# Sharing the copies of expert weights between GpSimd and DVE: two tiles each, in place of one and three

## Chip, core and metric

The kernel runs on one core of a Trainium2 chip. The metric is the device time of one launch in microseconds, lower is better; the runs are those of one program on the same inputs.

## What is computed

The input holds 8 sequences of 512 tokens with 128 features. The tokens are normalised, and two branches read the normalised tokens: an attention with 16 heads and a bias by relative position, and a mixture of experts, in which each token goes to 3 of 31 experts and all tokens to one shared one. Both are added to the input.

```
x = L0_attn_hidden_states            # (8, 512, 128)
xn = _layernorm(x, axis=-1)
x = x + attention(xn) + experts(xn)

# experts, for each of the 31 with its weights (128 x 128 each) and the gate g of each token
h = _gelu(x @ W1 + B1)
acc = acc + g[..., None] * (h @ W2 + B2)
```

## The kernel before

One program does the whole layer, with its order written out by hand for each engine; engines meet through semaphores. It computes the attention of two sequences first and routes the tokens beside it: each token's row is scattered by GpSimd's DMAs into a list of slots in which every expert owns whole tiles of 128 slots. Then comes the stage that the change touches, the expert groups. After it the attention of the other six sequences follows, with the experts' results gathered and added by GpSimd.

The stage works on 128 tiles of slots in 32 groups of 4 (GROUP). All 31 experts' weights (W1, W2 and the bias, 257 columns in all) lie in SBUF as `experts`. Which expert a tile belongs to is known only at run time, in `expert_of`. So the four experts' weights of a group are copied into `we`, a ring of three groups (W_RING), from which the matmuls read at fixed addresses. For that, an engine loads the expert's number from `expert_of` into a register and copies 128 x 257 words from a place that the register gives. Before, DVE copies the first three tiles of a group (lines 713 to 718) and GpSimd the last one (lines 416 to 419).

For a group g the loop of each engine does this:

- SP loads the slots' rows into `xg`, a ring of three (line 344).
- TensorE turns the tiles of group g (line 1249), does the hidden matmuls of group g-1 (line 1258) and the output matmuls of group g-2 (line 1266). The hidden matmuls wait for `we_ready` from DVE and `last_we_ready` from GpSimd, among others.
- DVE copies weights of group g and then the outputs of group g-2 from PSUM into `ye` (line 723).
- GpSimd copies its part of the weights of group g, and does nothing else in this stage.
- ScalarE copies the turned tiles out of PSUM (line 965), applies the gelu to group g-1 (line 971), and issues the store of the outputs of group g-2 (line 977).

Both copies wait for `ye_projected`: a place of the ring is free once the output matmuls of three groups before are done. The first three groups find the ring empty.

Of the kernel before, what the change touches and what calls it, by code (L numbers as in the profile page):

```python
# [30 lines left out]
E, TOP, INTER = 31, 3, 128  # L31
SLOTS = 128
GROUP = S // SLOTS
GROUPS = -(-((B * S * TOP + E * (SLOTS - 1)) // SLOTS) // GROUP)
ETILES = GROUPS * GROUP
XG_RING, W_RING, YE_RING = 3, 3, 3
LAG = 2
WCOLS = 2 * P + 1
LATE_EXPERTS = 10
RING_EXPERTS = 7  # L40
# [9 lines left out]
def attention_moe(nc, x, Wq, Wk, Wv, Wo, table, ws1, bs1, ws2, bs2, expert_rows, Be2, Wr, br, onehot, out):  # L50
    ctx = ExitStack()
    with ctx:
        def sb(name, shape, dt=F32):
            return ctx.enter_context(nc.sbuf_tensor(name, shape, dt))

        def sem(name):
            return ctx.enter_context(nc.semaphore(name))
# [28 lines left out]
        expert_of = sb("expert_of", [1, ETILES], I32)  # L86
# [45 lines left out]
        def xn_tile(t):  # L132
            return xn_half[t * 2 // NT][:, t % (NT // 2), :]
# [31 lines left out]

        experts = arena[:, 0:E * WCOLS].rearrange("p (e w) -> p e w", w=WCOLS)
        before = 4 * QT * S
        after = before + W_RING * GROUP * WCOLS
        assert E * WCOLS <= before and (RING + 1) * S <= LATE_EXPERTS * WCOLS <= 8 * S and RING_EXPERTS * WCOLS <= RING * S
        we = arena[:, before:after].rearrange("p (s t w) -> p s t w", s=W_RING, t=GROUP)  # L170
# [48 lines left out]
        experts_loaded, we_ready, last_we_ready = sem("experts_loaded"), sem("we_ready"), sem("last_we_ready")  # L219
# [5 lines left out]
        def cnt(n):  # L225

            return n + FREE
# [123 lines left out]
        def _(pool):  # L351
            g = nc.gpsimd
# [62 lines left out]

            for n in range(GROUPS):
                pool.wait_ge(ye_projected, cnt(n - W_RING + 1))
                e = pool.value_load(expert_of[0:1, n * GROUP + GROUP - 1:(n + 1) * GROUP], min_val=0, max_val=E - 1)
                g.tensor_copy(we[:, n % W_RING, GROUP - 1, :], experts[:, bass.ds(e, 1), :].rearrange("p a w -> p (a w)")).then_inc(last_we_ready, 1)
            for s in range(YE_RING):  # L420
                pool.wait_ge(ye_stored[s], dma(len(range(s, GROUPS, YE_RING))))

# [43 lines left out]
        def _(dve):  # L466
            w = nc.vector
# [63 lines left out]
            def copy_values(i, j, other_bank=None):  # L531
                _, bank_no, t, half = V_PLAN[j]
                bank_no = bank_no if other_bank is None else other_bank
                dve.wait_ge(v_projected, cnt(V_COUNT * i + j + 1))
                dve.wait_ge(attended, cnt(2 * HP * i - (0 if half else HP)))
                w.tensor_copy(v[half][:, t, :], proj_bank[bank_no][:, :]).then_inc(v_ready, 1)  # L536
# [120 lines left out]
            def attend(i, early, first, last):  # L657
                next_values = not last and not (early and not first)
                for m in range(SCORES):
# [14 lines left out]
                    if first and not early and m in (0, 1):  # L674
                        copy_outputs(GROUPS - LAG + m)
                    if first and not early and m in (1, 2):
# [35 lines left out]

            def copy_weights(g):
                dve.wait_ge(ye_projected, cnt(g - W_RING + 1))
                _, numbers = nc.values_load_multi_w_load_instructions(expert_of[0:1, g * GROUP:(g + 1) * GROUP - 1], engines=[mybir.EngineType.DVE], min_val=0, max_val=E - 1)
                for t, e in enumerate(numbers):
                    last = w.tensor_copy(we[:, g % W_RING, t, :], experts[:, bass.ds(e, 1), :].rearrange("p a w -> p (a w)"))
                last.then_inc(we_ready, 1)

            def copy_outputs(g):  # L720
                dve.wait_ge(ye_projected, cnt(g + 1))
                dve.wait_ge(ye_stored[g % YE_RING], dma(g // YE_RING))
                w.tensor_copy(ye[:, g % YE_RING, :], bank[4 + g % 2][:, :]).then_inc(ye_ready, 1)

            def close_phase(i, early):
                invert(HP * (i + 1) - 1, 1)
                spread_out(HP * (i + 1) - 1, 1)
                if early:
                    low_queries(HP * (i + 1) + 1, 1)
                    for a in range(2):  # L730
                        double_queries(HP * (i + 1) + 1, 1, a)
                context(HP * (i + 1) - 1, 1)
                if early:
                    dve.wait_ge(experts_loaded, 48)
                    dve.wait_ge(map_ready, 1)
                    copy_weights(0)
                sum_output(i)
                if early:
                    copy_weights(1)
                finish(i, early)  # L740


            for group in GROUPED:
                for c in group:
                    dve.wait_ge(x_loaded[c], 16)
                    for t in range(c * QT, (c + 1) * QT):
                        last = w.bn_stats(stats[:, t, :], x_all[:, t, :])
                    settle(last)
                    for t in range(c * QT, (c + 1) * QT):
                        last = w.bn_aggr(mv[:, t, :], stats[:, t, :])  # L750
# [11 lines left out]
            for c in BY_DVE:  # L762
                for t in range(c * QT, (c + 1) * QT):
                    last = w.tensor_scalar(xn_tile(t), x_all[:, t, :], f["rstd"][:, t:t + 1], f["shift"][:, t:t + 1], ALU.mult, ALU.add)
# [23 lines left out]
            close_phase(EARLY - 1, True)  # L788
            for g in range(LAG, GROUPS):
                copy_weights(g)  # L790
                copy_outputs(g - LAG)
            dve.wait_ge(last_we_ready, cnt(GROUPS))
# [7 lines left out]
        def _(act):  # L800
# [83 lines left out]
            def exp_table():  # L884
                a_.activation(f_scratch, f_scratch, ACT.Exp)
# [76 lines left out]
            def copy_turned(g):  # L962
                act.wait_ge(xe_turned, cnt(g + 1))
                act.wait_ge(he_projected, cnt(g - 1))
                a_.copy(xgT[g % 2], bank[g % 2][:, :]).then_inc(xe_ready, 1)

            def activate(g):
                act.wait_ge(he_projected, cnt(g + 1))
                act.wait_ge(ye_projected, cnt(g - 1))
                for t in range(GROUP):  # L970
                    last = a_.activation(heT[:, g % 2, t * SLOTS:(t + 1) * SLOTS], bank[2 + g % 2][:, t * SLOTS:(t + 1) * SLOTS],
                                         ACT.Gelu, bias=we[:, g % W_RING, t, 2 * P:2 * P + 1])
                last.then_inc(he_ready, 1)

            def store_group(g):
                act.wait_ge(ye_ready, cnt(g + 1))
                act.dma_start(expert_dram[g * S:(g + 1) * S, :].rearrange("(a p) d -> p a d", p=P),
                              ye[:, g % YE_RING, :].rearrange("p (a d) -> p a d", d=D)).then_inc(ye_stored[g % YE_RING], 16)
# [3 lines left out]
            activate(0)  # L982
            for g in range(LAG, GROUPS):
                copy_turned(g)
                activate(g - 1)
                store_group(g - LAG)
            activate(GROUPS - 1)
            exp_table()
            store_group(GROUPS - LAG)
            attend(EARLY, True, False)  # L990
# [8 lines left out]
        def _(pe):  # L999
# [72 lines left out]
            def project_values(i, j, queries, shared, keys_, other_bank=None):  # L1072
                _, bank_no, t, half = V_PLAN[j]
                bank_no = bank_no if other_bank is None else other_bank
                pe.wait_ge(v_ready, cnt(V_COUNT * i + j))
                if bank_no == 0:
                    pe.wait_ge(q_low_ready, cnt(queries))
                    pe.wait_ge(shares_ready, cnt(shared))
                else:
                    pe.wait_ge(k_ready, cnt(2 * keys_))  # L1080
                product(proj_bank[bank_no][:, :], lambda x: xnT[:, x, t * P:(t + 1) * P],
                        lambda x: wv[:, x, half * S:(half + 1) * S]).then_inc(v_projected, 1)
# [268 lines left out]
```

## Time and profile before

| | us |
|---|---|
| median of 3 runs | 1151.44 |
| the runs | 1148.74, 1151.47, 1151.44 |
| the profiled execution's own time | 1149.53 |
| its span, first to last instruction | 1147.9 |

| engine | busy us | share of the span |
|---|---|---|
| TensorE, matmuls (PE) | 1093.5 | 95% |
| TensorE, weight loads (PEld) | 785.8 | 68% |
| DVE | 866.6 | 75% |
| ScalarE (ACT) | 876.3 | 76% |
| GpSimd (POOL) | 306.9 | 27% |

The shares are means over stages. The expert groups lie between 325.9 and 400.1 us of the span. Busy time leaves out loads into registers and the arithmetic on them, so an engine that is "idle" before a copy may be working on the copy's address. Matmuls overlap, and their ends are modelled; the spacing of their starts is the safer reading.

### The profile page before, as it was taken

How to read it: one execution, taken by the hardware profiler on the slowest of the kernel's cores; microseconds unless marked ns; L12 is line 12 of the kernel's file. 1: busy time of each engine (PE TensorE's matmuls, PEld its weight loads, DVE VectorE, ACT ScalarE, POOL GpSimd, SP SyncE). 2: the span in 40 equal slices, each digit the busy share in tenths (PEclk: the TensorE clock that was granted, in tenths of full speed). 3: DMA queues.
4: the chain of work that ended last, by engine and by line, in shares of the span. 5: the costliest groups of instructions: out<-in, count | busy, mean ns of one | idle time of the engine just before them, and what ended most of it. 6: DMA issues, size and time to landing. Idle time of an engine off the chain costs nothing.

```text
span 1147.9 us, 22538 instructions
## 1 busy us (share of the span) xinstructions
PE 1093.5 (95%) x6997; PEld 785.8 (68%) x6997; DVE 866.6 (75%) x2705; ACT 876.3 (76%) x2033; POOL 306.9 (27%) x342
## 2 busy tenths in 40 slices
PE   5879999999899999989999999999999999999997
PEld 2566666777679977656776767666776777677764
DVE  6688997777755588877877777778777777778773
ACT  4866877788856688777887878877887778887884
POOL 2200047777011166770610042002400070002000
PEclk9999999999999999999999999999999999999999
DMA  7690002214167721110200010000100020000000
GB/s 224 225 413 23 1 29 68 89 65 157 42 179 218 212 72 54 47 51 8 67 10 1 1 54 25 1 1 24 54 1 1 21 57 1 1 1 22 1 1 10
DMA packets 67698, 72.71 MB, mean 63 GB/s; under 512 B 6465, under 2 KB 55392, under 8 KB 67456
## 3 DMA queue, kind: packets, MB, share of 16 engines
q1 hardware_dynamic: 38000, 37.68, 10.0%
q0 software_dynamic: 8224, 19.41, 5.7%
q10 hardware_dynamic: 21360, 14.21, 4.0%
q8 instruction: 59, 0.97, 0.3%
q14 instruction: 55, 0.45, 0.1%
HBM read 41.34 MB, written 29.93 MB: 62 GB/s over the span
## 4 chain that ended last, share of the span: by engine, by line
PE 85%; DVE 6%; issue 4%; DMA 2%; ACT 2%; SPq 0%; DVEq 0%; ACTq 0%
PE bank L1109 20%; PE bank L1089 19%; PE bank L1180 9%; PE bank L1179 9%; PE bank L1120 6%; PE bank L1012 4%; PE bank L1014 4%; PE bank L1013 3%; PE bank L1258 3%; PE bank L1266 2%; PE bank L1096 2%; DVE ctxT L513 2%; PE bank L1249 1%; DMA shared_outputs<-arena 1%; PE bank L1119 1%
## 5 line engine op out<-in xcount | busy, mean ns | idle before, releaser
L848 ACT ACTIVATE arena<-arena,zmin 128x512 f32<-128x512 f32 x512 | 371.4, 725 | 140.5 <-DVE zmin L669 135.3
L669 DVE CUSTOM_DVE_ANT_0 arena<-bank,strip 128x512 f32<-128x512 f32 x512 | 350.7, 688 | 105.8 <-issue 95.1
L823 ACT COPY arena<-bank 128x512 f32<-128x512 f32 x512 | 294.4, 576 | 64.9 <-PE bank L1089 58.2
L1089 PE MATMUL bank<-mirror,arena 128*128 128x128 f32 x2048 | 315.1, 277 | 13.0 <-ACT arena L823 12.9
L1089 PEld LDWEIGHTS bank<-mirror,arena 128*128 128x128 f32 x2048 | 241.2, 140 | 121.7 <-ACT arena L848 40.3
L1179 PE MATMUL bank<-keys,q_high 128*128 128x512 f32 x512 | 247.4, 483 | 4.7 <-DVE zmin L669 3.1
L1109 PE MATMUL bank<-arena 128*64 128x256 f32 x2048 | 248.8, 385 | 1.3 <-DVE arena L536 1.3
L1109 PEld LDWEIGHTS bank<-arena 128*64 128x64 f32 x2048 | 136.0, 136 | 103.8 <-issue 42.0
L1180 PE MATMUL bank<-keys,q_low 128*128 128x512 f32 x512 | 202.7, 396 | 0.0
L441 POOL TENSOR_TENSOR xin_rest<-xr,xin_rest 128x512 f32<-128x512 f32 x8 | 10.2, 1281 | 414.2 <-DVE o L529 414.2
L1179 PEld LDWEIGHTS bank<-keys,q_high 128*128 128x128 f32 x512 | 96.9, 189 | 29.9 <-issue 20.8
L1180 PEld LDWEIGHTS bank<-keys,q_low 128*128 128x128 f32 x512 | 97.5, 190 | 22.4 <-issue 14.1
L437 POOL DMA_INDIRECT picked<-expert_outputs,slot_b x96 | 93.2, 971 | 34.0 <-issue 29.2
L848 ACT ACTIVATION_READ_ACCUMULATOR arena<-arena,zmin 128x1 f32 x512 | 97.8, 191 | 0.0
L497 DVE TENSOR_TENSOR keys<-bank,keys 64x512 fp32r<-64x512 f32 x128 | 88.1, 688 | 12.2 <-ACT keys L816 8.5
L485 DVE SCALAR_TENSOR_TENSOR q_low<-bank,q_own 64x512 fp32r<-64x512 f32 x128 | 87.8, 686 | 3.7 <-ACT q_own L811 2.8
L668 DVE MEMSET zmin<- 128x1 f32 x512 | 30.2, 59 | 68.5 <-PE bank L1180 63.4
L816 ACT CAST keys<-bank 64x512 fp32r<-64x512 f32 x128 | 74.5, 582 | 1.6
L1120 PE MATMUL bank<-ctxT,wo 128*128 128x512 f32 x128 | 69.7, 627 | 3.3 <-DVE ctxT L513 1.8
L403 POOL DMA_INDIRECT expert_slots<-xr,slot_of x48 | 47.8, 997 | 82.8 <-DVE slot_of L598 68.4
L493 DVE CAST q_high<-q_own 64x512 fp32r<-64x512 f32 x128 | 59.7, 467 | 1.7
L492 DVE CAST q_high<-q_own 64x512 fp32r<-64x512 f32 x128 | 56.0, 438 | 2.1
(175 smaller groups left out, 1335.6 us busy)
## 6 DMA issues: line engine op xcount, KB each, us to landing
expert_slots<-picked SPq DMA_DIRECT2D x16, 512.0 KB, 13.1
picked<-expert_slots SPq DMA_DIRECT2D x32, 256.0 KB, 3.2
expert_outputs<-arena ACTq DMA_DIRECT2D x32, 256.0 KB, 3.5
strip<-bias_by_position SPq DMA_DIRECT2D x16, 448.0 KB, 7.7
xr<-normalised POOLq DMA_DIRECT2D x12, 256.0 KB, 3.3
arena<-in_expert_rows_dram ACTq DMA_DIRECT2D x1, 2698.5 KB
arena<-_attn_hidden_states_dram SPq DMA_DIRECT2D x8, 256.0 KB, 6.8
normalised<-arena SPq DMA_DIRECT2D x2, 1024.0 KB, 6.5
```

Of the source, the lines that this page charges most:

```text
L437: g.indirect_dma_start(out=picked[:, t, k, :], out_offset=None, in_=expert_dram[:, :], in_offset=bass.IndirectOffsetOnAxis(ap=slot_b[:, t, ...
L485: last = w.scalar_tensor_tensor(reversed_rows(q_low[own, parity, a, :]), tiles(proj_bank[0][own, :]), -SCALE, reversed_rows(q_own[own, :]. ...
L497: w.tensor_tensor(keys[half_of(1 - a), parity, a, :], proj_bank[1][half_of(a), :], keys[half_of(a), parity, a, :].bitcast(F32), ALU.subtra ...
L669: w.tensor_tensor_reduce(out=probs[:, m % RING, :], in0=score_bank[m % 2][:, :], in1=strip[:, u, (QT - 1 - qt) * P:(QT - 1 - qt) * P + S], ...
L816: a_.copy(keys[half_of(a), parity, a, :], proj_bank[1][half_of(a), :]).then_inc(k_high_ready, 1)
L823: a_.copy(pT[:, half % 2, a, :, m % 2 * P:(m % 2 + 1) * P], turn_bank[m % 2][:, :].rearrange("p (k q) -> p k q", k=QT)).then_inc(pT_ready, 1)
L848: a_.activation(tile, tile, ACT.Exp, bias=zmin[:, k:k + 1], scale=-1.0, accum_out=psums[:, parity, qt, a:a + 1]).then_inc(exped, 1)
L1089: last = T.transpose(turn_bank[m % 2][:, kt * P:(kt + 1) * P], probs[:, m % RING, kt * P:(kt + 1) * P], mirror[:, :])
L1109: last = T.matmul(ctx_bank[half_of(a), rows], v[h * 2 // H][:, kt, h % (H // 2) * DH:(h % (H // 2) + 1) * DH], pT[:, part, a, kt, :], star ...
L1120: T.matmul(att_bank[:, :], wo[:, hp, :], ctxT[:, hp % 2, :], start=hp == 0, stop=hp == HP - 1).then_inc(mixed, 1)
L1179: T.matmul(score_bank[m % 2][:, :], q_high[:, parity, a, rows], keys[:, parity, a, :], start=True, stop=False)
L1180: T.matmul(score_bank[m % 2][:, :], q_low[:, parity, a, rows], keys[:, parity, a, :], start=False, stop=True).then_inc(scored, 1)
```

## The change

A constant BY_DVE_TILES = 2 says how many tiles of a group DVE copies; GpSimd copies the rest. DVE's loop loads two numbers and copies two tiles a group in place of three; GpSimd's loop loads and copies two in place of one, each with its own load, and signals behind the second.

```
@@ -35,6 +35,7 @@
+BY_DVE_TILES = 2
@@ -415,8 +416,10 @@
             for n in range(GROUPS):
                 pool.wait_ge(ye_projected, cnt(n - W_RING + 1))
-                e = pool.value_load(expert_of[0:1, n * GROUP + GROUP - 1:(n + 1) * GROUP], min_val=0, max_val=E - 1)
-                g.tensor_copy(we[:, n % W_RING, GROUP - 1, :], experts[:, bass.ds(e, 1), :].rearrange("p a w -> p (a w)")).then_inc(last_we_ready, 1)
+                for t in range(BY_DVE_TILES, GROUP):
+                    e = pool.value_load(expert_of[0:1, n * GROUP + t:n * GROUP + t + 1], min_val=0, max_val=E - 1)
+                    last = g.tensor_copy(we[:, n % W_RING, t, :], experts[:, bass.ds(e, 1), :].rearrange("p a w -> p (a w)"))
+                last.then_inc(last_we_ready, 1)
@@ -712,7 +715,7 @@
             def copy_weights(g):
                 dve.wait_ge(ye_projected, cnt(g - W_RING + 1))
-                _, numbers = nc.values_load_multi_w_load_instructions(expert_of[0:1, g * GROUP:(g + 1) * GROUP - 1], engines=[mybir.EngineType.DVE], min_val=0, max_val=E - 1)
+                _, numbers = nc.values_load_multi_w_load_instructions(expert_of[0:1, g * GROUP:g * GROUP + BY_DVE_TILES], engines=[mybir.EngineType.DVE], min_val=0, max_val=E - 1)
```

In the rows below `arena` holds `experts`, `we` and `ye`, and ISA stands for the instructions on registers. On DVE, one group in the middle of the stage reads so before, from one copy of outputs to the next:

```order
L723 COPY arena<-bank 128x512 [waits ye_stored1,ye_projected]
L715 TENSOR_LOAD expert_of [waits ye_projected]
L715 ISA x6
L717 ISA
L717 COPY arena<-arena 128x257
L717 ISA
L717 COPY arena<-arena 128x257
L717 ISA
L717 COPY arena<-arena 128x257
L723 COPY arena<-bank 128x512 [waits ye_stored2,ye_projected]
```

And so after (the lines of DVE's code have moved down by three):

```order
L726 COPY arena<-bank 128x512 [waits ye_stored1,ye_projected]
L718 TENSOR_LOAD expert_of [waits ye_projected]
L718 ISA x4
L720 ISA
L720 COPY arena<-arena 128x257
L720 ISA
L720 COPY arena<-arena 128x257
L726 COPY arena<-bank 128x512 [waits ye_stored2,ye_projected]
```

One copy and the register work of one number are gone; the load of the numbers and the waits are the same.

On GpSimd the first groups of the stage read so before, one tile to a group:

```order
L418 TENSOR_LOAD expert_of [waits ye_projected]
L418 ISA x2
L419 ISA
L419 COPY arena<-arena 128x257
L418 TENSOR_LOAD expert_of [waits ye_projected]
L418 ISA x2
```

And so after:

```order
L420 TENSOR_LOAD expert_of [waits ye_projected]
L420 ISA x2
L421 ISA
L421 COPY arena<-arena 128x257
L420 TENSOR_LOAD expert_of
L420 ISA x2
L421 ISA
L421 COPY arena<-arena 128x257
```

The second tile of a group has its own load, without a wait of its own, and stands behind the first tile's copy. The rows of TensorE, ScalarE and SP are the same before and after.

## Rows read from the trace of the kernel before

**Rows 1.** The page, part 4: the chain that ended last, by engine.
```profile
PE 85%; DVE 6%; issue 4%; DMA 2%; ACT 2%; SPq 0%; DVEq 0%; ACTq 0%
```
**Rows 2.** Busy time by engine (instructions) in a stretch, granted clock, DMA share, GB/s.
```profile
325.90:400.10 74.20, 72.65 (x613) 68.83 (x613) 40.80 (x125) 49.72 (x154) 11.65 (x29) 1.00 0.73 208
```
**Rows 3.** Timeline, TensorE, 347.2 to 352: start, length, engine, line, operation [idle before].
```profile
349.43 1.06 PE L1258 MATMUL bank<-o,arena 128*128 128x128 f32 x8
...
351.22 0.60 PE L1249 MATMUL bank<-ident,picked 128*128 128x128 f32 x4
351.74 0.46 PE L1258 MATMUL bank<-xin_rest,arena 128*128 128x128 f32 x2
```
**Rows 4.** The chain that ended last, 325 to 402: start, length, piece.
```profile
346.89 0.24 issue
...
351.38 0.44 PE bank L1249 x4
...
395.04 0.43 issue
```
**Rows 5.** Timeline, TensorE, 322 to 331.
```profile
325.91 1.13 PE L1258 MATMUL bank<-o,arena 128*128 128x128 f32 x8 [0.60 <-issue]
...
330.19 1.06 PE L1258 MATMUL bank<-o,arena 128*128 128x128 f32 x8
```
**Rows 6.** Timeline, all engines, 399 to 404.7.
```profile
399.27 0.70 DVE L717 COPY arena<-arena 128x257 f32 x3 [1.05 <-issue]
...
400.07 1.13 PE L1258 MATMUL bank<-xin_rest,arena 128*128 128x128 f32 x8 [0.35 <-issue]
```
**Rows 7.** Timeline, DVE, 355.6 to 361.3.
```profile
358.07 0.70 DVE L717 COPY arena<-arena 128x257 f32 x3 [1.08 <-issue]
...
360.46 0.70 DVE L717 COPY arena<-arena 128x257 f32 x3 [1.10 <-issue]
```
**Rows 8.** Timeline, TensorE, 355.6 to 361.3.
```profile
358.87 1.13 PE L1258 MATMUL bank<-o,arena 128*128 128x128 f32 x8
...
361.26 0.35 PE L1258 MATMUL bank<-xin_rest,arena 128*128 128x128 f32 x1
```
**Rows 9.** Timeline, GpSimd, 347.2 to 361.3.
```profile
349.88 0.40 POOL L419 COPY arena<-arena 128x257 f32 x1 [2.14 <-PE bank L1266]
```
**Rows 10.** Lines 715 and 418, register work: count, least/middle/most ns, first and last start.
```profile
L715 DVEq FUSED_REGOPS  x96: 183/190/206, 323.6 to 398.9; - x96
...
L715 DVEq TENSOR_LOAD <-expert_of x32: 744/900/1425, 322.5 to 397.5; - x32
...
L418 POOLq TENSOR_LOAD <-expert_of x32: 286/464/970, 322.5 to 397.5; - x32
```
**Rows 11.** Timeline, DVE, 347.2 to 352.
```profile
349.19 0.69 DVE L723 COPY arena<-bank 128x512 f32<-128x512 f32 x1
350.93 0.70 DVE L717 COPY arena<-arena 128x257 f32 x3 [1.05 <-issue]
```
**Rows 12.** Timeline, GpSimd, 323 to 329.5.
```profile
324.18 0.40 POOL L419 COPY arena<-arena 128x257 f32 x1 [0.29 <-issue]
324.86 0.40 POOL L419 COPY arena<-arena 128x257 f32 x1 [0.28 <-issue]
```
**Rows 13.** Timeline, DVE, 322 to 368.5.
```profile
324.91 0.91 DVE L717 COPY arena<-arena 128x257 f32 x3 [1.98 <-issue]
...
365.73 0.50 DVE L717 COPY arena<-arena 128x257 f32 x2 [0.21 <-issue]
```
**Rows 14.** Timeline, ScalarE, 355.6 to 361.3; ACTq is its queue issuing a DMA.
```profile
357.02 0.37 ACTq L977 DMA_DIRECT2D expert_outputs<-arena  x1
357.48 0.59 ACT L965 COPY o<-bank 128x512 f32<-128x512 f32 x1 [0.67 <-DVE arena L723]
357.97 1.15 ACT L971 ACTIVATE ctxT<-bank,arena 128x128 f32<-128x128 f32 x4
```
**Rows 15.** Line 344, the loads of tokens: from issue to landing.
```profile
DMA to landing us min/median/max: 2.8/3.2/5.8
```

## Prediction

> **What bounds the kernel now.** The chain that ended last lies on TensorE for 85% of the span [rows 1]. The change touches one stage only, the expert groups from 326 to 400 us, so the question is what ends each group there. TensorE's granted clock is 1.00 in it, and its busy time is 72.65 of 74.20 us [rows 2]. That looks full, but the busy share counts modelled ends; spacings tell more.
>
> TensorE does three things per group: turns four token tiles (line 1249), then the hidden matmuls of the group before (1258), then the output matmuls of the one before that (1266). Where it waits for nothing, 1258 starts at 349.43 and 1249, behind 1258 and 1266, at 351.22 [rows 3]; the turns take 0.44 by the chain [rows 4]. This makes 1.79 + 0.44 = **2.23 us, TensorE's floor for a group**, 0.89 or 0.90 of it for each of 1258 and 1266. The hidden matmuls of group 2 start at 330.19 [rows 5] and those of group 31 at 400.07 [rows 6]: 69.88 us over 29 steps, or **2.41 us a group**. So 0.18 us a group is waiting.
>
> For whom? The three weight copies on DVE begin at 358.07 and 360.46 and take 0.70 each time [rows 7]. They end at 358.77 and 361.16, and the hidden matmuls start at 358.87 and 361.26 [rows 8]: 0.10 later each time. The same 0.10 us stands in 27 of the 32 groups, to the last one (399.27 + 0.70, then 400.07) [rows 6]. GpSimd's one copy, at 349.88 where DVE's first starts at 350.93, is a microsecond earlier [rows 9, 11]. So DVE's copies release TensorE. The profile calls this wait "issue", so no table names it.
>
> Why is DVE late? It is not full (40.80 of 74.20 us busy) [rows 2]. It may start on a group only when the outputs of three groups before are done; then it loads the expert numbers into registers (0.744 us at least, 0.900 in the middle), works through three numbers (0.190 us each and gaps) [rows 10], and copies three tiles. Before its copies it sits idle for 1.08 and 1.10 us [rows 7]. In its best case the outputs are seen at 349.19, where line 723 starts, and the first copy comes at 350.93 [rows 11]: 1.74 us later. The third ends at 351.63, and the hidden matmuls, for which TensorE was free at 351.22 + 0.44 = 351.66, start at 351.74 [rows 3]. Counted from the sight of the outputs, TensorE is free at +2.47 and DVE lets it go at +2.55. With the middling load of 0.900 it is +2.71.
>
> **The change part by part.**
>
> Removed from DVE: one number and one copy a group. A number costs between 0.19 us (the row) and 0.33 us (1.74 less 0.744, over three). I take 0.28: GpSimd, which does one number between two copies, sits idle for 0.28 and 0.29 us there [rows 12]. A copy is worth 0.20 us, since three take 0.70 and two 0.50 [rows 7, 13]. DVE's first copy then comes at 1.74 - 0.28 = +1.46, its second ends at 1.46 + 0.50 = +1.96, and TensorE may go at +2.06, where it is free at +2.47. The cover is 0.41 us.
>
> Added on GpSimd: one load of a number and one copy. When nothing made it wait, its second and third copies started at 324.18 and 324.86 [rows 12], so one more tile costs 0.68 us with its load. Its copy at 349.88 comes 0.69 after 349.19 [rows 9, 11]; the second would start at +1.37 and end at +1.77, and with the same 0.10 TensorE is released at +1.87. GpSimd's cover is 0.60 us, and its turn of 1.77 us fits into 2.23. Behind it stand only its own next loads. No wait is added on any engine, and no other queue's rows change.
>
> New: the two engines' copies now meet. GpSimd's second copy fills +1.37 to +1.77, and DVE's first begins at +1.46. Before, they met only at the start: there DVE's first triple took 0.91 us in place of 0.70 while a GpSimd copy ran at 324.86 [rows 12, 13]. That bounds a meeting between 0 and the 0.40 us of a whole GpSimd copy; I take the row's 0.21. DVE then releases TensorE at +2.27, still 0.20 us ahead; at 0.40 it is +2.46, level with TensorE.
> The Trainium skill (SBUF — State Buffer, "Who interferes with whom") says that DVE, while it runs a copy in a mode that takes both of its ports, and GpSimd shut each other out for the whole instruction. It speaks against this change, and the triple of 0.91 us agrees with it. By the rule alone the meeting costs the rest of the GpSimd copy, +1.77 - 1.46 = 0.31 us, and DVE would still be 0.10 us ahead.
>
> What is late next? ScalarE: its copy starts 0.46 after the issue of a DMA (357.02, 357.48), and its four activations end at 357.97 + 1.15 = 359.12, 1.64 after that [rows 14]: 0.46 + 1.64 = 2.10 us of its own, under 2.23 by a little. The loads of tokens land in 3.2 us, 5.8 at most, against three groups less the turns, 3 x 2.23 - 0.44 = 6.25 [rows 15]; they stay hidden.
>
> **The sum.** The 29 steps from group 2 to 31: 69.88 - 29 x 2.23 = 5.21 us. The start: TensorE stands 0.60 us before its first hidden matmuls at 325.91 [rows 5], and groups 0 to 2 take 330.19 - 325.91 = 4.28 against some 4.0 of its own work (two floors less one round of outputs, and 0.44 for line 1125: 4.46 - 0.89 + 0.44); of these 0.9 us I take less than half, 0.4, because GpSimd now copies six tiles in a row there beside DVE. Against it stand the irregular stalls. The chain has four pieces of "issue" ahead of the hidden matmuls in these steps, from 0.24 to 0.43 us [rows 4], where a copy or a load came late by itself (at 365.73, 0.21 us idle between two copies of one triple [rows 13]). A lateness of 0.3 to 0.5 us is more than the 0.20 of cover, so I leave 0.1, 0.1, 0.2 and 0.3, together 0.7 us. The gain is 5.21 + 0.4 - 0.7 = **4.9 us**, and TensorE's chain carries it to the end, since every later stage starts from it.
>
> The profiled execution took 1149.53 us, so its sum gives 1144.6. The runs shown (1148.74, 1151.44, 1151.47) and this one have their middle at 1150.5, and their median of three lies 1.9 above the profiled one. I predict from the middle: 1150.5 - 4.9 = **1145.6 us**.
>
> **The rivals.**
>
> *The meeting costs more.* If DVE waits for a whole GpSimd copy (0.40) and its load stays at 0.900 rather than 0.744, it lets TensorE go at 2.46 + 0.16 = +2.62, 0.15 late. The loop hidden matmuls of group n, outputs of n-1, load for n+2 spans two groups, so 0.07 us a group comes back, 29 x 0.07 = 2.0 us: a gain of 2.9, 1147.6 us. For it: the ranges do overlap. Against: a DVE that is ahead is idle when the outputs come, and in such cases (349.19) the load was the short one.
>
> *GpSimd becomes the bound, and the kernel is slower.* If the second load can't overlap the first copy once the queue runs in step with TensorE, a tile costs the whole way from outputs to copy's end, 0.69 + 0.40 = 1.09 us, or 1.27 with its load at 0.464 in place of 0.286 [rows 10]; two take 2.54. From 2.41 us a group on, this is slower than now: 29 x (2.54 - 2.41) = 3.8 us, 1154.3. Against it speak the two copies 0.68 us apart.
>
> *Another wait holds the group at 2.41.* ScalarE's turn has a margin of only 0.1 us and also waits for DVE's line 723. If it, or the attention that follows, keeps the old pace, the time is 1150.5.
>
> **How the numbers follow.** Forecast 0.68, dearer meeting 0.15, another wait 0.11, GpSimd as the bound 0.06. About 0.3%, 3.45 us, is what a measurement of this kernel can tell from no change. Faster by more: nearly all of the forecast (0.66) and half of the dearer meeting (0.08), 0.74. Within it: the rest of these and the third rival, 0.20. Slower: 0.06. The forecast's gain lies between 3.5 and 6.0 us (no start gain and stalls of 1.7, or all of it and no stalls); with most of the spread of the runs this is 1143.0 to 1147.6, and the dearer meeting carries the upper end to 1148.2.
>
> **What would show it.** After the change the hidden matmuls should start 2.23 us apart, without the 0.10 us behind DVE's copies; GpSimd's copies should come in pairs some 0.7 us apart; DVE's pair should begin about 1.5 to 1.7 us after line 723's start and be at most 0.4 longer than 0.50. The stage from group 2 to 31 should last about 65.4 us. If the hidden matmuls follow a GpSimd copy by 0.10 us, the second rival holds; if they follow DVE's pair, the first; if ScalarE's copy is last, the third. A later stage that is longer than before by what this one lost would overturn the last step.

## The result, and the profile after

The changed kernel takes 1146.11 us (median of five runs, 1143.61 to 1146.25), the kernel before 1149.80 in its five. The ratio is 0.9957, with an interval of 0.9940 to 0.9973: **faster by 0.43%**. In a later comparison the ratio was 0.9957 again, [0.9942, 0.9972]. The predicted 1145.6 us is 0.5 from the measured time, in part by luck: the medians lie 3.7 us apart, where a gain of 4.9 was forecast, and the prediction started from 1150.5, 0.7 above the kernel before in its five runs. The wait that it named is the one that the traces show; two of its prices did not come out, and the experiments show which.

The profiled execution took 1146.25 us, its span 1144.6. Lines behind 419 have moved: 1249, 1258 and 1266 are now 1252, 1261 and 1269; 715, 717 and 723 are 718, 720 and 726. First the page's part 4, the chain by engine, as [rows 1]:

```profile
PE 85%; DVE 6%; issue 3%; DMA 2%; ACT 2%; SPq 0%; DVEq 0%; ACTq 0%
```

The "issue" share fell from 4 to 3%. The busy times in the stage, as [rows 2], then a stretch far ahead of it, needed below:

```profile
327.20:396.70 69.50, 69.17 (x614) 68.28 (x613) 41.88 (x94) 49.77 (x154) 25.52 (x62) 1.00 0.80 225
...
60.00:90.00 30.00, 26.86 (x159) 19.75 (x158) 23.71 (x88) 18.40 (x43) 3.41 (x6) 0.87 0.95 376
```

TensorE is busy for 69.17 of 69.50 us. Its timeline, in four places:

```profile
324.22 1.09 PE L1252 MATMUL bank<-ident,picked 128*128 128x128 f32 x8
...
327.25 1.05 PE L1261 MATMUL bank<-o,arena 128*128 128x128 f32 x8
...
331.69 1.06 PE L1261 MATMUL bank<-o,arena 128*128 128x128 f32 x8
...
338.36 1.06 PE L1261 MATMUL bank<-xin_rest,arena 128*128 128x128 f32 x8
339.25 1.06 PE L1269 MATMUL bank<-arena,ctxT 128*128 128x128 f32 x8
340.15 0.60 PE L1252 MATMUL bank<-ident,picked 128*128 128x128 f32 x4
340.58 1.06 PE L1261 MATMUL bank<-o,arena 128*128 128x128 f32 x8
...
396.62 1.13 PE L1261 MATMUL bank<-xin_rest,arena 128*128 128x128 f32 x8 [0.23 <-DVE arena L720]
```

Hidden matmuls start at 338.36 and 340.58: 2.22 us, TensorE's floor. From group 2 (331.69) to group 31 (396.62) it is **64.93 us**, where it was 69.88; 65.4 was predicted. Ahead of the first hidden matmuls (327.25) the idle 0.60 us of [rows 5] is gone. DVE's timeline, as [rows 7, 11]:

```profile
338.12 0.69 DVE L726 COPY arena<-bank 128x512 f32<-128x512 f32 x1
339.60 0.70 DVE L720 COPY arena<-arena 128x257 f32 x2 [0.79 <-issue]
340.35 0.69 DVE L726 COPY arena<-bank 128x512 f32<-128x512 f32 x1
```

ScalarE's, as [rows 14]:

```profile
339.31 0.59 ACT L968 COPY o<-bank 128x512 f32<-128x512 f32 x1 [0.30 <-issue]
...
341.53 0.59 ACT L968 COPY xin_rest<-bank 128x512 f32<-128x512 f32 x1 [0.59 <-DVE arena L726]
```

GpSimd's, as [rows 9, 12]:

```profile
339.06 0.40 POOL L421 COPY arena<-arena 128x257 f32 x1 [1.11 <-PE bank L1269]
339.72 0.43 POOL L421 COPY arena<-arena 128x257 f32 x1 [0.26 <-issue]
```

The register loads (least/middle/most ns), as [rows 10]:

```profile
L718 DVEq TENSOR_LOAD <-expert_of x32: 526/764/889, 324.6 to 394.2; - x32
...
L420 POOLq TENSOR_LOAD <-expert_of x64: 282/290/662, 324.6 to 395.2; - x64
```

DVE's pair starts 1.48 us behind line 726 and ends at 340.30, GpSimd's pair ends at 340.15, and the hidden matmuls start at 340.58. ScalarE turns in 2.22 us, at TensorE's pace.

**Why the span fell by only 3.3 us.** From the first turns of the stage to the end of the span it was 1147.9 - 322.12 = 825.8 us before and is 1144.6 - 324.22 = 820.4 after: 5.4 less. The other 2.1 us were lost ahead of the stage, where the code is the same. From 60 to 90 us TensorE's granted clock is 0.87 of full speed in the mean (row above). It is 0.50, its lower level (1.2 GHz), from 58 to 64 us, after TensorE had run nothing from 56 to 58. The same stretch of the kernel before has 0.94, with 0.50 from 68 to 70 us, after nothing from 64 to 66:

```profile
60.00:90.00 30.00, 25.96 (x172) 20.15 (x172) 24.99 (x91) 19.75 (x46) 3.43 (x6) 0.94 0.96 381
```

Another execution of the changed kernel, from the later comparison, has 0.94 there, first turns at 322.66 and a span of 1142.8: 820.1 us from the turns on. So this loss belongs to the execution, not to the change. The clock is not shown to be all of it: e3, e6 and e10 below have 0.94 in this stretch too, and their first turns come at 323.4 to 323.9.

### The profile page after: what moved, and what is told of

Its sections match the earlier page's. It is cut to its first block, busy times and chain, and to the rows that moved or that the text cites. A ratio compares the mean times of both kernels' runs of the same rounds, so it can differ in the third digit from the quotient of the medians.

```text
span 1144.6 us, 22570 instructions
## 1 busy us (share of the span) xinstructions
PE 1092.8 (95%) x6997; PEld 786.9 (69%) x6997; DVE 868.4 (76%) x2673; ACT 877.3 (77%) x2033; POOL 319.3 (28%) x374
## 4 chain that ended last, share of the span: by engine, by line
PE 85%; DVE 6%; issue 3%; DMA 2%; ACT 2%; SPq 0%; DVEq 0%; ACTq 0%
PE bank L1112 20%; PE bank L1092 19%; PE bank L1182 9%; PE bank L1183 9%; PE bank L1123 6%; PE bank L1015 4%; PE bank L1017 3%; PE bank L1016 3%; PE bank L1261 3%; PE bank L1269 2%; PE bank L1099 2%; DVE ctxT L516 2%; PE bank L1252 1%; DMA shared_outputs<-arena 1%; PE bank L1122 1%
```

## The experiments

"The stage" is the time from the hidden matmuls of group 2 to those of group 31 in the profiled execution; whole times are set beside the kernel before on the same chip, and one without a spread is a single run. The edits are to the changed kernel unless said otherwise.

**What bounded the kernel before.** The prediction let DVE start on a group when the outputs of three groups before are done. Rows that it did not use show whether DVE waited for them. The first is from DVE's timeline:

```profile
351.55 0.68 DVE L723 COPY arena<-bank 128x512 f32<-128x512 f32 x1
```

From TensorE's, one group earlier and this one:

```profile
347.13 1.13 PE L1258 MATMUL bank<-xin_rest,arena 128*128 128x128 f32 x8 [0.24 <-issue]
348.10 1.06 PE L1266 MATMUL bank<-arena,ctxT 128*128 128x128 f32 x8
...
350.32 1.06 PE L1266 MATMUL bank<-arena,ctxT 128*128 128x128 f32 x8
```

And the register loads between 351.3 and 352.5 us, with their first and last start:

```profile
L418 POOLq TENSOR_LOAD <-expert_of x1: 539/539/539, 351.4 to 351.4; - x1
L715 DVEq TENSOR_LOAD <-expert_of x1: 981/981/981, 351.4 to 351.4; - x1
```

The outputs were done at 350.32 + 1.06 = 351.38. DVE copied them at 351.55, as soon as its triple let it (0.62 behind the triple's start, in the middle of 29 groups too). That copy waited for nobody, but it is not what the weights hang on. DVE's load of the next numbers starts at 351.43, 0.05 behind the outputs and ahead of that copy, and GpSimd's at 351.42. The 0.05 stands in 25 of 29 groups: **DVE's register work waits for TensorE's outputs**, and the hidden matmuls wait for DVE's copies.

This makes a loop over two groups: hidden matmuls that waited, the outputs 0.97 behind their start (0.89 where they did not wait), 1.06 until these are done, 0.05 to the load, the way from the load's start to the first copy, the copies, and 0.10 to the hidden matmuls two groups on. In several runs below the group's time is half of this loop and at most 0.05 for irregular stalls (us; middle values of 29 groups, but the mean in the last column):

| kernel | load to copies | copies | half the loop | stage / 29 |
|---|---|---|---|---|
| before | 1.89 | 0.70 | 2.38 | 2.41 |
| e1, a number more | 1.93 | 0.50 | 2.30 | 2.33 |
| e2, a copy more | 1.45 | 0.90 | 2.26 | 2.29 |
| e5, four tiles on DVE | 1.72 | 0.90 | 2.40 | 2.44 |
| e8, before without token loads | 1.73 | 0.70 | 2.30 | 2.35 |
| e10, before with a load of four | 1.81 | 0.70 | 2.34 | 2.37 |
| the changed kernel | 1.47 | 0.70 | 2.18 | 2.24 |

The parts of a closed loop add up to the group's time whoever waits; that the loop binds is shown by the 0.05 and the 0.10. In the changed kernel it is shorter than TensorE's own 2.22, which binds there. By itself DVE would have been faster before, too: in three of the four groups in which the load comes later than the outputs, it starts 0.40 behind the triple's start, so that DVE's own turn is 0.40 + 1.89 = 2.29 us.

**e1_three_numbers: the number comes back, the copy doesn't.**

```
-expert_of[0:1, g * GROUP:g * GROUP + BY_DVE_TILES]
+expert_of[0:1, g * GROUP:g * GROUP + BY_DVE_TILES + 1]
...
-for t, e in enumerate(numbers):
+for t, e in enumerate(numbers[:BY_DVE_TILES]):
```

> From the changed kernel; DVE loads and works through three expert numbers again, but copies two tiles. The result is the same. Stage means from the hidden matmuls of group 2 to those of group 31: 69.88 us before, 64.93 in the changed kernel. Theory (DVE's chain of load, numbers and copies is what let TensorE go late; now TensorE's own 2.22 us a group is the limit): DVE's first copy comes 1.74 us after line 726's start, with the load as slow as in the middle of the changed kernel (0.25 more) 1.99; two copies of 0.50 and 0.10 to the matmuls make +2.34 to +2.59 against TensorE's +2.47. So the number alone gives back between nothing and 0.16 us a group: stage 64.9 to 69.3, and the hidden matmuls follow DVE's pair by 0.10 us where it is over 65.5. Rival (only the copy counts, since the profile calls the register work idle): the stage stays at 64.9 with DVE's release as far ahead as in the changed kernel, 0.17 us.

The stage took 67.57 us, the whole 1146.01 (before 1148.4). DVE's timeline:

```profile
337.66 0.50 DVE L720 COPY arena<-arena 128x257 f32 x2 [1.15 <-issue]
...
340.00 0.50 DVE L720 COPY arena<-arena 128x257 f32 x2 [1.25 <-issue]
```

TensorE's timeline:

```profile
340.60 0.57 PE L1261 MATMUL bank<-xin_rest,arena 128*128 128x128 f32 x3
```

DVE's register loads:

```profile
L718 DVEq TENSOR_LOAD <-expert_of x32: 744/939/1405, 321.4 to 394.4; - x32
```

The hidden matmuls are again 0.10 behind DVE's copies (340.50, 340.60), and the pair is 0.50 long, as it no longer meets GpSimd. One number that no copy uses is worth 67.57 - 64.93 = 2.6 us. The load alone is 744 ns at least for three, 526 for two.

**e2_three_copies: the copy comes back, the number doesn't.** The third copy goes to words that nobody reads.

```
-for t, e in enumerate(numbers):
+for t, e in enumerate([*numbers, numbers[-1]]):
+    to = we[:, g % W_RING, t, :] if t < BY_DVE_TILES else spare[:, g % 2, :]
```

> From the changed kernel; DVE loads two numbers, but copies three tiles, the third one a second time into words that nobody reads. GpSimd still copies two. The result is the same. Theory: DVE's first copy comes about 1.4 us after line 726's start, three copies with one meeting take 0.70 + 0.21, and with 0.10 to the matmuls TensorE is let go at +2.4 to +2.5 against +2.47: the copy alone gives back little, stage 64.9 to 66.5. Rival (DVE's copies, not its numbers, were the late part): the stage comes close to the old one, 68 us or more.

The stage took 66.31 us, the whole 1145.06 (before 1148.4): the copy alone is worth 1.4 us. Number and copy, put back one at a time, give 4.0 of the 4.95 us; the number is the larger part. Neither is a pure price: the pair of e1 no longer meets GpSimd's copy, and the triple of e2 still does.

**e3_no_second_copy: GpSimd keeps one copy.**

```
-for t in range(BY_DVE_TILES, GROUP):
+for t in range(GROUP - 1, GROUP):
```

> From the changed kernel; GpSimd copies one tile a group again and DVE two: the third tile of each group is not copied at all, so its outputs are not the reference's. This takes away the meeting of the two engines' copies and GpSimd's added work, and nothing else. Theory: what GpSimd got is free, since TensorE's 2.22 us a group is the limit; stage 64.9 +- 0.3, and DVE's pair takes 0.50 us in place of the 0.70 that it takes in the changed kernel beside GpSimd's second copy. Rival (the meeting or GpSimd still hold up TensorE): the stage is shorter than 64.5 us.

The stage took 64.52 us, 0.08 under the theory's range and 0.02 above the rival's limit, and so decides for neither; the whole took 1146.19 (before 1148.4). DVE's pair:

```profile
340.12 0.50 DVE L720 COPY arena<-arena 128x257 f32 x2 [0.78 <-issue]
```

Its 0.50 in place of 0.70 shows the meeting: 0.20 us a group. It is nearly all covered, since GpSimd's second tile costs the stage 0.41 us over 29 groups, 0.23 of it in the last step (1.95 us here, 2.18 in the changed kernel).

**e4_gpsimd_three and e5_dve_four: one tile further either way.**

```
-BY_DVE_TILES = 2
+BY_DVE_TILES = 1
```

> GpSimd copies three tiles of a group and DVE one. The result is the same. Theory (one tile more costs GpSimd 0.68 us, as its loads overlap its copies): the first copy at +0.69 to +0.94, the third one 1.37 later, its end at +2.45 to +2.70, the matmuls at +2.55 to +2.80 against +2.47: GpSimd becomes the bound by 0.1 to 0.3 us in a loop of two groups, stage 65.5 to 69.5, the hidden matmuls 0.10 to 0.15 us after GpSimd's third copy. Rival (a tile costs GpSimd its whole way, 1.09 us or more): three take 3.27 us a group, stage 94 us or more.

The stage took 75.70 us, 2.61 a group, the whole 1155.42 (before 1148.4): slower than before, above what the theory expected and far under the rival's 94. GpSimd's timeline:

```profile
347.30 0.40 POOL L421 COPY arena<-arena 128x257 f32 x1 [0.27 <-issue]
348.79 0.40 POOL L421 COPY arena<-arena 128x257 f32 x1 [1.08 <-issue]
```

TensorE's timeline:

```profile
349.44 0.35 PE L1261 MATMUL bank<-xin_rest,arena 128*128 128x128 f32 x1 [0.38 <-POOL arena L421]
```

GpSimd's register loads:

```profile
L420 POOLq TENSOR_LOAD <-expert_of x96: 282/287/969, 323.0 to 405.0; - x96
```

Two things were missing in the expectation. The copy ends at 349.19 and TensorE starts at 349.44: 0.25 later, where it is 0.10 behind DVE. And the last load of a group is slow in many groups, up to 0.97 us: there the gap ahead of the copy is 1.08 in place of 0.27.

```
-BY_DVE_TILES = 2
+BY_DVE_TILES = 4
...
-last.then_inc(last_we_ready, 1)
+pool.sem_inc(last_we_ready, 1)
```

> DVE copies all four tiles of a group and GpSimd none. The result is the same. DVE's load of the numbers takes 0.53 us for two and 0.75 for three at its shortest, so about 0.97 for four; four numbers of 0.28, 0.16 of the rest, and the first copy comes +2.25 after line 726 starts, the last one ends at +3.16, TensorE is let go at +3.26, or +3.5 with loads that are 0.25 slower, against its own +2.47. Theory A (the wait closes over a loop of two groups: hidden matmuls of n, outputs of n-1, load for n+2): half of the lateness a group, 2.62 to 2.75 us, stage from group 2 to 31 76 to 80 us. Theory B (DVE's own turn is the bound, since its next load is behind line 726 in its queue): first copy plus 0.81 us to the next line 726, 3.06 to 3.3 us a group, stage 89 to 96 us.

The stage took 70.79 us, under both expectations; the whole was 1155.53 (before 1150.3), because groups 0 to 2 took 6.6 us in place of 4.28, and from the first turns to the first hidden matmuls it was 5.7 in place of 3.8. The load of four numbers:

```profile
L718 DVEq TENSOR_LOAD <-expert_of x32: 339/454/668, 324.8 to 402.6; - x32
```

339 ns at least, less than for two or three, and 0.45 us in the middle, where about 0.97 was taken. With what the trace has, the loop of theory A comes to 2.40 us a group, and the stage takes 2.44: the loop is right, its load was not. Theory B fails in its mechanism: the load does not stand behind line 726's copy but starts 0.15 ahead of it in the middle. Where it comes later than the outputs, it mostly starts 0.53 behind the start of the four copies, which makes DVE's own turn 0.53 + 1.72 = 2.25 us, less than the loop.

**e6_no_token_loads, e7_gpsimd_three_no_token_loads, e8_before_no_token_loads: why are some loads slow?** The loads of tokens into `xg` run through the stage. From the fourth group on they are left out, on the changed kernel (e6), on e4 (e7) and on the kernel before (e8).

```
+if g >= XG_RING:
+    sp.sem_inc(xg_loaded[g % XG_RING], 16)
+    continue
```

> The changed kernel, but from the fourth group on SP loads no tokens (it signals at once; the three first groups' tokens are used over and over, so the outputs are not the reference's). In the changed kernel GpSimd's first load of a number takes 0.54 us in nearly every group and its second 0.29; the token load of 256 KB is under way at the first. Theory (a load into registers is slowed by 0.25 us while tokens land in SBUF): GpSimd's first loads fall to 0.29 and DVE's from 0.76 to 0.53, GpSimd's first copy comes 0.69 after line 726's start instead of 0.94; the stage stays at TensorE's floor, 64.4 to 64.9 us. Rival (they are slow because both engines load at the same time): 0.54 and 0.76 as before.

> GpSimd copies three tiles and DVE one, and no tokens are loaded from the fourth group on (outputs are not the reference's). With tokens the stage took 75.7 us, and GpSimd's third load of a group took 0.66 to 0.97 us in many groups. Theory (those loads were slow because of the token loads): every load takes 0.29, the third copy ends +2.42 after line 726 starts, and as TensorE's hidden matmuls follow GpSimd's last copy by 0.25 us, they start at +2.67 against TensorE's own +2.47; over a loop of two groups 2.33 us a group, stage 66.5 to 69.5. Rival (GpSimd's three tiles cost this much by themselves): the stage stays over 73 us.

> The kernel before the change, without token loads from the fourth group on (outputs are not the reference's). Theory: DVE's load of three numbers takes 0.75 us in each group instead of 0.90 in the middle, TensorE is let go at +2.55 against +2.47: 2.25 to 2.31 us a group and a stage of 65.3 to 67 us. Rival (slow loads are not what made 2.41 us of it): 69 us or more.

The stages: 64.44 (e6, was 64.93), 70.41 (e7, was 75.70) and 68.10 us (e8, was 69.88). The whole times: 1144.53, 1151.73 and 1147.97 (before 1150.3). The register loads of e6:

```profile
L721 DVEq TENSOR_LOAD <-expert_of x32: 524/539/997, 324.7 to 393.5; - x32
...
L423 POOLq TENSOR_LOAD <-expert_of x64: 281/289/788, 324.7 to 394.3; - x64
```

Those of GpSimd in e7:

```profile
L423 POOLq TENSOR_LOAD <-expert_of x96: 281/285/785, 323.8 to 400.5; - x96
```

Those of DVE in e8:

```profile
L718 DVEq TENSOR_LOAD <-expert_of x32: 743/747/1220, 321.9 to 395.2; - x32
```

The middle load of DVE falls from 764 to 539 ns in e6 and from 900 to 747 in e8. So the arrival of tokens slows register loads by 0.15 to 0.23 us in the middle. This was half of what e4 lost: 5.3 of 10.8 us. The other half stays without the tokens, a little more than was expected, and is put down to GpSimd's three tiles and the later release, which no run parts. In e8 the middle step is 2.30 us, as half the loop and inside the 2.25 to 2.31 expected; four stalls of 2.60 to 2.70 us lift the stage above the range of the theory, and it stays under the rival's 69.

**e9_early_numbers: take the register work out of the way.** If the way from the outputs over the load to the copies is the wait, it should vanish when both engines load their numbers earlier: GpSimd ahead of its wait, DVE one group ahead, between the copies and the outputs.

```
+                numbers = [pool.value_load(...) for t in range(BY_DVE_TILES, GROUP)]
                 pool.wait_ge(ye_projected, cnt(n - W_RING + 1))
...
                 copy_weights(g)
+                load_numbers(g + 1)
                 copy_outputs(g - LAG)
```

> The changed kernel with the loads of expert numbers taken ahead: GpSimd loads a group's two numbers before it waits for the outputs, DVE loads the next group's two before it copies outputs. The result is the same. Theory: what separated the outputs from DVE's first copy was the load and the work on numbers; with these ahead, DVE's first copy follows line 729 or so at +0.7 us instead of +1.5, both engines release TensorE over 0.5 us early, and TensorE goes at its floor in every group: stage from group 2 to 31 64.4 to 64.6 us (64.93 in the changed kernel), and the last step of 2.18 us, with no turns in it, falls to about 1.8. In the whole time it is 0.5 to 1.2 us below the changed kernel, too little to be told apart in its runs. Rival (the remaining stalls have nothing to do with the loads): stage 64.9, last step 2.18.

The stage took 64.04 us, with 2.22 or 2.23 in every step but the last, 1.79, and no stall. DVE's timeline:

```profile
338.07 0.69 DVE L731 COPY arena<-bank 128x512 f32<-128x512 f32 x1 [0.99 <-PE bank L1278]
338.68 0.62 DVE L725 COPY arena<-arena 128x257 f32 x2
```

TensorE's timeline:

```profile
338.30 1.06 PE L1270 MATMUL bank<-o,arena 128*128 128x128 f32 x8
...
340.53 0.72 PE L1270 MATMUL bank<-xin_rest,arena 128*128 128x128 f32 x5
```

Now DVE waits for TensorE, 0.99 us a group, and its pair ends at 339.30, 1.23 ahead of the hidden matmuls. The whole took 1142.98 us (1141.40 to 1143.33) against 1148.9: ratio 0.9942 [0.9929, 0.9955]. Of all kernels here it has the lowest median and the shortest stage.

**e10_before_four_numbers: the kernel before with the short load.** DVE loads four numbers and uses three.

```
-expert_of[0:1, g * GROUP:(g + 1) * GROUP - 1]
+expert_of[0:1, g * GROUP:(g + 1) * GROUP]
...
-for t, e in enumerate(numbers):
+for t, e in enumerate(numbers[:GROUP - 1]):
```

> The kernel before the change, with one edit: DVE loads four numbers of a group and works through four, and copies three tiles as it did. The result is the same. At the shortest, DVE's load took 0.30 us for one number, 0.53 for two, 0.74 for three, but 0.34 for four. Theory (the load of three is what made the old kernel late): 0.34 + 4 x 0.28 + 0.16 = 1.62 us to the first copy instead of 1.74, TensorE is let go at +2.43, and +2.68 with loads that are 0.25 slower, against +2.47: 2.22 to 2.34 us a group, stage 65.5 to 68.5 us with the irregular stalls (69.88 before). Rival (register work does not count): no change, 69.5 to 70.5.

The stage took 68.60 us, 1.3 less than before, just above the range of the theory; the whole took 1149.21 in one run, where nothing of that can be seen. The load:

```profile
L715 DVEq TENSOR_LOAD <-expert_of x32: 342/498/1071, 323.8 to 397.6; - x32
```

It is 0.4 us shorter in the middle, but the fourth number's arithmetic takes most of it back: the copies come 0.08 earlier.

**a2_changed_again: the changed kernel once more, beside e9 on one chip.**

> The changed kernel once more, on the same chip as the two above. Its stage from group 2 to 31 should take 64.9 us again, and its whole time should be 5.4 us below that of the kernel before, of which 4.95 come from these 29 steps and the rest from the start of the stage.

1144.30 us (1141.95 to 1147.25) against 1148.9, and 65.04 us for the stage. Its runs overlap with e9's, so that e9 is faster than the change is shown for the stage (1.0 us), not for the whole.

**e11_old_split_early_numbers: e9 with the old split.** Three tiles on DVE, one on GpSimd, numbers early.

```
-BY_DVE_TILES = 2
+BY_DVE_TILES = 3
```

> The split of before, DVE three tiles and GpSimd one, but with the loads of numbers taken ahead as in the run with early numbers (64.04 us from group 2 to 31, 1142.98 us). The result is the same. Theory (the old kernel's wait was the way from the outputs through the load and the numbers to the copies, not the number of copies): DVE's three copies follow its copy of outputs at +0.6 and end at +1.4, TensorE is let go at +1.5 against its own +2.47, and no tile has to move: stage 64.0 to 66 us, where the upper end is for DVE's queue, in which the load of three (0.75 us), three numbers (0.84) and the rest just fit into 2.22 us. Rival (DVE's third copy and number are too much wherever they stand): 68 us or more.

The stage took 64.41 us, the whole 1144.99 (1144.19 to 1148.89) against 1149.98: ratio 0.9960 [0.9944, 0.9975]. No tile had to move. DVE's copies start 0.61 behind the outputs in place of 1.76:

```profile
336.84 0.69 DVE L731 COPY arena<-bank 128x512 f32<-128x512 f32 x1 [0.83 <-PE bank L1278]
337.45 0.69 DVE L725 COPY arena<-arena 128x257 f32 x3
```

## Why the prediction was right, and where it was wrong

- **The bound.** That TensorE stood 0.18 us a group behind DVE's copies, in a wait that the page calls "issue", and that its floor is 2.23 us: held. Most steps now take 2.22.
- **Why DVE is late.** This held. The load stands 0.05 us behind the outputs in 25 of 29 groups, and the loop over two groups, with which the prediction priced its first rival, comes to 4.77 us, 2.38 a group, the middle step of the kernel before. One term was missing: outputs behind hidden matmuls that waited start 0.08 us later (0.97, not 0.89). The forecast doesn't use it, since once DVE is ahead, TensorE's floor sets the group.
- **DVE's part.** First copy at +1.46 predicted, +1.48 measured; meeting 0.21 predicted, 0.20 measured (e3); cover 0.20 predicted, and now 340.58 - 340.30 - 0.10 = 0.18. Who meets whom was the other way round: DVE's copy starts first (339.60), GpSimd's second behind it (339.72), and that takes 0.43 in place of 0.40. The Trainium skill (SBUF — State Buffer, "Who interferes with whom") lets GpSimd and a DVE copy in a mode that takes both of its ports shut each other out for a whole instruction, which gave an estimate of 0.31 us with GpSimd first. The meeting is seen; with DVE first it costs 0.20, half a GpSimd copy, and the measured number decides.
- **The number's price** was mis-sized. 0.28 us was taken for its arithmetic. With it goes a part of the load: 744 ns at least for three numbers, 526 for two, 0.22 less. This didn't show, since the load for two takes 764 ns in the middle, slowed by the tokens (e6: 539). Two errors of nearly the same size cancelled, so that +1.46 came out is luck; and a DVE that is ahead did not get the short load, as the prediction argued against its first rival.
- **GpSimd's cover** was wrong: 0.60 us predicted, 340.58 - 340.15 - 0.25 = 0.18 measured. The first copy comes 0.94 behind line 726 (339.06), not 0.69, as the first load of a group meets the tokens; the release costs 0.25, not 0.10. The rival in which GpSimd binds was nearer than its chance of 0.06 says: the hidden matmuls of groups 14 and 27 start 0.25 behind GpSimd's pair, and with one tile more (e4) the kernel is slower by 7 us.
- **ScalarE** was said to be late next, with 2.10 us of its own. It turns at 2.22, and e6 and e9 keep to TensorE's floor with the same ScalarE: it binds nothing.
- **Start and stalls.** The start was priced at 0.4 us; from the first turns to the hidden matmuls of group 31 it was 400.07 - 322.12 = 77.95 and is 72.40, 5.55 less, of which 0.60 lies ahead of group 2. The stalls were priced at 0.7: against e9's stage, 64.04, which has none, 0.89 is left. The floor of the 29 steps was put at 64.67 and is that 64.04, mainly because the last step has no turns in it (0.44). What makes single copies late stays open; in e9 no lateness reaches TensorE.
- **To the end.** 5.55 us gained in the stage, 5.4 in the time from its first turns to the end: the chain carried it, as predicted.

## What to carry to other kernels

A helper engine that feeds TensorE from run-time addresses can pay more for the register work than for the copies: here a number cost 2.6 us over the stage, a copy 1.4, and no row of busy time holds the number. So load registers ahead of the wait before moving work between engines. And to see what an engine waits for, look at the first instruction behind the wait, register loads included, and not at its next copy: here the load started 0.05 us behind the outputs while the engine was still copying. Where such a wait closes over two groups, 0.1 us on the way costs 0.05 a group, until TensorE's own work is the longer.

## What the runs showed of the hardware

- A register load of one, two or three numbers takes 0.30, 0.53 and 0.74 us at least (e4's DVE load of one: row below), but one of four takes 0.34. The Trainium skill (Runtime: NRT & Kernel Launch, "Instruction fetch mechanics") puts a TENSOR_LOAD at about 200 ns a register, even in bulk. The first three agree, with 0.22 a number; the four do not, and there the measurement decides.

```profile
L718 DVEq TENSOR_LOAD <-expert_of x32: 303/308/730, 323.0 to 403.7; - x32
```

- Register loads out of SBUF slow down while tokens arrive there by DMA: DVE's of two numbers from 539 to 764 ns in the middle (e6 and the changed kernel).
- TensorE starts 0.25 us behind the end of a GpSimd copy that it waited for, and 0.10 behind one of DVE.
- DVE's register load starts 0.05 us behind the outputs that it waits for, while the engine is still copying (351.43, with the triple's end at 351.63).
- The granted clock of one stretch with the same code, 60 to 90 us, was 0.87 of full speed in one execution and 0.89 to 0.97 in the other 13, and the first turns of the stage came between 321.1 and 324.2 us.
